# Audio tower on one core: late units and tail reordered, two xn by ScalarE, weight splits and additions moved between engines

**Profiler page.** The page is one execution under the profiler, slowest core; times in us unless marked ns, Lnnn a source line. Parts: engine busy times, 40 slices in busy tenths (PEclk is TensorE's granted clock), DMA queues, the critical chain, the costliest instruction groups (busy, mean ns, idle before and its releaser), DMA issues.

```text
span 157.2 us, 4441 instructions
## 1 busy us (share of the span) xinstructions
PE 147.4 (94%) x1701; PEld 124.0 (79%) x1704; DVE 104.4 (66%) x258; ACT 88.9 (57%) x210; POOL 76.4 (49%) x104
## 2 busy tenths in 40 slices
PE   7999998999999999999789999969999999999991
PEld 2478773787777888788577799948989999999980
DVE  2937978769566776678988557587766757466401
ACT  3484357345666764767540146567879769284411
POOL 8900003599699612237985229900489782341000
PEclk9999999999999999999999999999999999999999
DMA  5899916994000080000027000950034000000002
GB/s 152 275 407 355 374 75 178 374 370 147 8 0 4 4 250 21 4 4 4 4 23 250 0 4 11 322 201 0 2 143 128 0 2 4 0 0 0 4 0 83
DMA packets 10902, 16.47 MB, mean 105 GB/s; under 512 B 705, under 2 KB 6658, under 8 KB 10882
## 3 DMA queue, kind: packets, MB, share of 16 engines
q1 hardware_dynamic: 10592, 16.00, 30.0%
q10 hardware_dynamic: 290, 0.18, 0.4%
HBM read 15.86 MB, written 0.33 MB: 103 GB/s over the span
## 4 chain that ended last, share of the span: by engine, by line
PE 67%; ACT 9%; DVE 9%; POOL 7%; issue 5%; DVEq 0%; ACTq 0%
PE ps L384 9%; PE ps L385 7%; PE ps L386 7%; PE ps L754 4%; PE ps L751 4%; PE ps L752 4%; PE ps L518 4%; PE ps L471 4%; PE ps L618 3%; POOL exp_lo L1054 3%; PE ps L599 3%; ACT hid_hi L950 3%; PE ps L527 2%; POOL prob L1046 2%; PE ps L392 2%
## 5 line engine op out<-in xcount | busy, mean ns | idle before, releaser
L1054 POOL TENSOR_TENSOR exp_lo<-raw,exp_hi 128x512 fp32r<-128x512 f32 x26 | 34.2, 1341 | 20.6 <-ACT exp_hi L911 19.8
L950 ACT ACTIVATE hid_hi<-relu 128x320 fp32r<-128x320 f32 x32 | 14.9, 465 | 13.9 <-DVE relu L1386 10.5
L751 PE MATMUL ps<-hid_hi,exp_hi 128*128 128x320 f32 x64 | 20.3, 317 | 1.4 <-DVE hid_lo L1395 0.9
L384 PE MATMUL ps<-xT_hi,exp_hi 128*128 128x320 f32 (+2 forms) x66 | 20.7, 314 | 0.2
L385 PE MATMUL ps<-xT_lo,exp_hi 128*128 128x320 f32 (+2 forms) x66 | 20.3, 307 | 0.0
L386 PE MATMUL ps<-xT_hi,exp_lo 128*128 128x320 f32 (+2 forms) x66 | 20.2, 307 | 0.0
L754 PE MATMUL ps<-hid_hi,exp_lo 128*128 128x320 f32 x64 | 19.8, 309 | 0.0
L752 PE MATMUL ps<-hid_lo,exp_hi 128*128 128x320 f32 x64 | 19.8, 309 | 0.0
L911 ACT ACTIVATE exp_hi<-raw 128x512 fp32r<-128x512 f32 x32 | 19.0, 620 | 0.0
L1395 DVE TENSOR_TENSOR hid_lo<-ps,hid_hi 128x320 fp32r<-128x320 f32 x24 | 11.8, 492 | 7.8 <-ACT ps L951 7.6
L1046 POOL TENSOR_TENSOR prob<-prob,ssum 128x240 f32<-128x240 f32 x12 | 8.2, 684 | 14.8 <-DVE ssum L1244 14.8
(11 more groups left out here) (181 smaller groups left out, 361.4 us busy)
## 6 DMA issues: line engine op xcount, KB each, us to landing
raw<-in_W SPq DMA_DIRECT2D x16, 512.0 KB, 6.8
qkv_raw<-in_w_qkv SPq DMA_DIRECT2D x6, 512.0 KB, 10.9
w_s<-in_w SPq DMA_DIRECT2D x3, 640.0 KB, 7.6
raw<-in_w_out SPq DMA_DIRECT2D x1, 1024.0 KB
rows_s<-in_rows SPq DMA_DIRECT2D x1, 384.0 KB, 10.8
xw_s<-in_xw SPq DMA_DIRECT2D x1, 256.0 KB, 2.6
xw_s<-in_xw SPq DMA_DIRECT2D x1, 224.0 KB, 3.5
consts_s<-in_consts SPq DMA_DIRECT2D x1, 170.0 KB, 10.7
```

The source lines that it names most:

```text
L384: pe.matmul(dst, w_hi, x_hi, start=(start and i == 0), stop=False)
L751: pe.matmul(dst, w_hi, x_hi, start=False, stop=False)
L950: act.activation(hid_hi[:, n % (2 * HK), :], relu[:, n % (2 * HK), :], ACT.Square).then_inc(hid_high, 1)
L1054: pool.tensor_tensor(exp_lo[:, slot, a], raw[:, j % RAW_SLOTS, a], exp_hi[:, slot, a].bitcast(F32), ALU.subtract).then_inc(raw_low_pool, 1)
```

**Old kernel.**

- Three runs: 159.09, 162.07, 162.07 us
- Profiled execution: time, span: 159.03 us, 157.2 us
- PE matmul busy, weight loads: 147.4 us (94%), 124.0 us (79%)
- VectorE, ScalarE, GpSimd busy: 104.4 us (66%), 88.9 us (57%), 76.4 us (49%)
- Granted TensorE clock: 1.00
- PE busy in 70 to 80, 80 to 84, 100 to 110 us: 9.10 of 10, 3.33 of 4, 8.56 of 10 us
- Bytes moved: 16.47 MB, mean 105 GB/s

**Task.**

```python
h = _L0_tok_ref(x, ...)                                   # 64 x 5 tokens x 256
h = h + _L0_attn_ref(_layernorm(h), w_qkv, w_out, ...)    # 32 heads of 32, over the 5 tokens of a clip;
                                                          # ends with a layer norm (gamma, beta)
h = h + _L0_ffn_ref(_layernorm(h), Wg, W1, W2)            # 8 experts, the top 2 of the softmax of h @ Wg
# each expert: square(relu(t @ W1[e])) @ W2[e], weighted by its share and added up
```

**Patch.** Orders on all engines are changed; the arithmetic stays.

- GpSimd's addition of beta (`hb`) goes from before the first unit to units 4 to 6; its zeroing of the pads of `att` goes behind the bias parts. VectorE forms the rest of the last QKV piece after copying K instead of before.
- The output products of units 7 and 8 change places, and VectorE takes `attended` first in units 9 to 11. Output statistics of stack 0 are taken in unit 10.
- The rests of weight pieces: VectorE keeps three (3,1), (2,2), (2,3), all after the gates; GpSimd makes the others. Pieces (5,0) and (5,1) move from before the experts into the second expert.
- `xn` of stacks 0 and 1 is made by ScalarE as `h * rstd + shifted`, and GpSimd makes `shifted = -mean * rstd`.
- The gates' products are cut into `gate_high` and `gate_rest`, and the tail's orders on TensorE and VectorE change.

```diff
-TAIL_WARM = (2, 4, 2, 2)
+TAIL_WARM = (3, 2, 1)
...
-                  9: [("out", 2), ("out", 6)], 10: [("out", 5), ("out", 7)], 11: [("out", 8)]}
+                  9: [("out", 2), ("out", 6)], 10: [("out", 5), ("out", 8)], 11: [("out", 7)]}
...
-        split_after[7], split_after[8], split_after[9] = [(1, 0), (1, 1)], [(2, 0), (2, 1), (3, 0)], [(1, 2), (1, 3), (3, 1)]
-        split_after[10], split_after[11] = [(2, 2), (2, 3)], [(3, 2), (3, 3)]
-        late_first = {4: [(4, 0)], 5: [(4, 1)], 7: [(5, 0), (5, 1)]}
-        by_dve = [(1, 0), (2, 0), (3, 1), (2, 2), (2, 3), (5, 0)]
+        split_after[7], split_after[8], split_after[9] = [(1, 0), (1, 1)], [(2, 0), (2, 1)], [(3, 0), (1, 2)]
+        split_after[10], split_after[11] = [(3, 1), (2, 2)], [(1, 3), (2, 3), (3, 2), (3, 3)]
+        late_first = {4: [(4, 0)], 5: [(4, 1)]}
+        by_dve = [(3, 1), (2, 2), (2, 3)]
...
-            if e >= 2 and e + 3 < EXPERTS:
+            if e + 3 < EXPERTS:
                 late_after[e] += [(e + 4, 0), (e + 4, 1)]
... (TensorE: turn, tail, gates)
-                pe.wait_ge(xn_ready, STACKS * n + s + 1)
+                if n == 1 and s < STACKS - 1:
+                    pe.wait_ge(xn_act, s + 1)
+                else:
+                    pe.wait_ge(xn_ready, s + 1 if n == 0 else STACKS + 1)
...
+            out_project(UNITS - 2)
             pv(UNITS - 1)
-            out_project(UNITS - 2)
+            keep_warm(TAIL_WARM[0], ACC_BANK[0])
+            out_project(UNITS - 1)
             add_residual(0)
-            out_project(UNITS - 1)
             add_residual(1)
             turn(1, 0, TURN_BANK[0])
             pe.wait_ge(out_read, 2)
             keep_warm(TAIL_WARM[1], SHARE_BANK[0])
-            split_ready(STACKS + 1)
...
-            gate(0)
-            up(0, range(0, 1), 0, TILE)
+            gate_high(0)
+            add_residual(2)
+            gate_rest(0)
+            turn(1, 1, TURN_BANK[1])
             keep_warm(TAIL_WARM[2], UP_BANK[2])
-            turn(1, 1, TURN_BANK[1])
-            add_residual(2)
-            keep_warm(TAIL_WARM[3], UP_BANK[2])
             pe.wait_ge(out_read, STACKS)
             turn(1, 2, TURN_BANK[2])
-            split_ready(STACKS + 2)
-            gate(1)
-            split_ready(STACKS + 3)
-            gate(2)
+            gate_high(1)
+            up(0, range(0, 1), 0, TILE)
+            gate_rest(1)
+            gate_high(2)
+            gate_rest(2)
             up(0, range(0, 1), TILE, REAL)
... (ScalarE)
+            def normalized(s):
+                act.wait_ge(shift_ready, s + 1)
+                act.activation(xn[:, s, :], h[:, s, :], ACT.Identity, bias=shifted[:, s:s + 1], scale=rstd[:, 3, s:s + 1])\
+                   .then_inc(xn_act, 1)
             for s in range(STACKS):
+                if s < STACKS - 1:
+                    normalized(s)
                 turned(1, s, TURN_BANK[s])
... (GpSimd)
-            pool.wait_ge(h_ready, STACKS)
-            for s in range(STACKS):
+            def add_beta(s):
+                pool.wait_ge(h_ready, s + 1)
                 pool.tensor_tensor(hb[:, s, :], h[:, s, :], rows_s[:, ROW_BETA, :], ALU.add).then_inc(hb_ready, 1)
...
+                elif u < PIECES + STACKS:
+                    add_beta(u - PIECES)
...
+            def shift_by_mean(s):
+                pool.wait_ge(mv_ready[3], s + 1)
+                pool.tensor_scalar(var[:, 0, s:s + 1], mv[:, 2, s, 0:1], -1.0, 0.0, ALU.mult, ALU.add).then_inc(mean_turned, 1)
+                ln_root(3, s)
+                pool.wait_ge(mean_turned, s + 1)
+                pool.wait_ge(root[3], s + 1)
+                pool.tensor_tensor(shifted[:, s:s + 1], var[:, 0, s:s + 1], rstd[:, 3, s:s + 1], ALU.mult).then_inc(shift_ready, 1)
             ln_root(2, 0)
             ln_root(2, 1)
-            ln_root(3, 0)
-            ln_root(3, 1)
+            shift_by_mean(0)
             ln_root(2, 2)
+            shift_by_mean(1)
             ln_root(3, 2)
... (VectorE)
-            rest_qkv(5)
...
             k_copy(before_units)
+            rest_qkv(5)
...
             for u in range(UNITS):
+                if u >= 9:
+                    attended(u - 2)
                 top(u)
                 shift(u)
...
-                if u >= 2:
+                if 2 <= u < 9:
                     attended(u - 2)
-                if u == UNITS - 1:
-                    out_stats(0)
...
-                for j, piece in split_after[u - 1] if 8 <= u <= 10 else []:
-                    if not for_pool(j, piece):
-                        split(j, piece)
-            out_mean(0)
+                if u == UNITS - 2:
+                    out_stats(0)
+                    out_mean(0)
             centred(0)
+            attended(UNITS - 2)
             turn_probs(UNITS - 1)
-            attended(UNITS - 2)
             out_stats(1)
             out_mean(1)
+            centred(1)
             residual(0)
+            attended(UNITS - 1)
             residual_moments(0)
-            centred(1)
-            attended(UNITS - 1)
             residual(1)
-            residual_moments(1)
-            normalize(3, 0)
             out_stats(2)
             out_mean(2)
             centred(2)
-            turned(1, 0, TURN_BANK[0])
+            residual_moments(1)
             residual(2)
             residual_moments(2)
-            normalize(3, 1)
+            turned(1, 0, TURN_BANK[0])
             normalize(3, 2)
...
```

More of the change, by code:

```diff
@@ L185, in build @@
         rstd = sb("rstd", [P, 4, STACKS])
+        shifted = sb("shifted", [P, STACKS])
         stats = sb("stats", [P, STACKS, 6])
@@ L234, in build @@
         gate_split, zeros_ready = sem("gate_split"), sem("zeros_ready")
+        mean_turned, shift_ready, xn_act = sem("mean_turned"), sem("shift_ready"), sem("xn_act")
         rope_part, rope_y = sem("rope_part"), sem("rope_y")
@@ L664, in _ @@
                 fill(fill_b[u])
-            keep_warm(TAIL_WARM[0], ACC_BANK[0])
             def add_residual(s):
@@ L711, in up, with gate_pairs, gate_high, gate_rest @@
                         mm.then_inc(up_mm, 1)
-            def gate(s):
+            def gate_pairs(s):
                 a = slice(TILE * s, TILE * (s + 1))
-                product(pe, ps[0:TILE, SHARE_BANK[0], EXPERTS * s:EXPERTS * (s + 1)],
-                        [((xT_hi[:, k, a], xT_lo[:, k, a]), (gate_hi[:, k, :], gate_lo[:, k, :]))
-                         for k in range(KC)]).then_inc(gate_mm, 1)
+                return (ps[0:TILE, SHARE_BANK[0], EXPERTS * s:EXPERTS * (s + 1)],
+                        [((xT_hi[:, k, a], xT_lo[:, k, a]), (gate_hi[:, k, :], gate_lo[:, k, :])) for k in range(KC)])
+            def gate_high(s):
+                pe.wait_ge(xT_high, STACKS + s + 1)
+                product_high(pe, *gate_pairs(s))
+            def gate_rest(s):
+                pe.wait_ge(xT_low, STACKS + s + 1)
+                product_rest(pe, *gate_pairs(s)).then_inc(gate_mm, 1)
             def turn_roots():
@@ L929, in _ @@
                 follow(fill_b[u])
+                if u == UNITS - 1:
+                    attended(u)
                 for j, piece in split_after[u]:
                     split(j, piece)
-            attended(UNITS - 1)
+            def normalized(s):
+                act.wait_ge(shift_ready, s + 1)
+                act.activation(xn[:, s, :], h[:, s, :], ACT.Identity, bias=shifted[:, s:s + 1], scale=rstd[:, 3, s:s + 1])\
+                   .then_inc(xn_act, 1)
             for s in range(STACKS):
+                if s < STACKS - 1:
+                    normalized(s)
                 turned(1, s, TURN_BANK[s])
@@ L1019, in _ @@
             pool.tensor_copy(sel_s[:], pick_s[:, :, None].broadcast_to([P, EXPERTS, P])).then_inc(sel_ready, 1)
+            pool.wait_ge(ld_rows, 16)
+            b_row = rows_s[:, ROW_BOUT, :]
+            pool.wait_ge(sel_ready, 1)
+            pool.wait_ge(bout_ready, 1)
+            pool.tensor_copy(bout_rl[0:1, :], b_row[0:1, :]).then_inc(bout_ready, 1)
+            pool.tensor_copy(bout_hi[32:33, :], b_row[32:33, :]).then_inc(bout_ready, 1)
+            pool.wait_ge(bout_ready, 3)
+            pool.tensor_tensor(bout_rl[32:33, :], b_row[32:33, :], bout_hi[32:33, :].bitcast(F32), ALU.subtract).then_inc(bout_ready, 1)
+            pool.wait_ge(bout_ready, 4)
             pool.wait_ge(qkv_low, len(piece_order))
@@ L1025, in _ @@
             ms.then_inc(att_zero, 1)
[L1027 to L1035, removed]
-            pool.wait_ge(h_ready, STACKS)
-            pool.wait_ge(bout_ready, 4)
-            for s in range(STACKS):
+            def add_beta(s):
+                pool.wait_ge(h_ready, s + 1)
+                pool.wait_ge(bout_ready, 4)
                 pool.tensor_tensor(hb[:, s, :], h[:, s, :], rows_s[:, ROW_BETA, :], ALU.add).then_inc(hb_ready, 1)
@@ L1082, in _ @@
             pool.wait_ge(root_split, 2)
-            for j, piece in (it for some in (split_after[11], *late_first.values()) for it in some):
```

(8 more changed lines are left out.)

**After the run.** Faster: a run takes 0.7% less time than it did.

Over 20 executions of each, the changed kernel has a median of 159.22 us (157.17 to 162.92) and the kernel before 159.38 us (158.39 to 162.07); the ratio of the undisturbed executions is 0.993, 95% interval 0.9903 to 0.9957, about 1.1 us faster. One thing is needed to read this number: the ratio leaves out the longest executions of both kernels, for the changed kernel those of 160.5 us and more, in which the granted TensorE clock falls in the tail (mean 0.965 to 0.967), and still counts four with a shorter fall (158.21 to 159.32 us, 0.978 to 0.983) beside seven at 0.999 or 1.000 (157.17 to 157.72 us).

A forecast was written before the change was run, and what follows sets the result against it. With TensorE 94% busy with matmuls, only its holes and the chains behind them could be won back: 0.6 + 0.2 + 0.4 + 1.0 = 2.2 us off 159.03, less what coincides, about 157.2 us, between 155.0 and 159.8.

The forecast's parts named there:

- Early, 0.6 us: TensorE's waits for K's copy (0.28 us) and first probabilities (0.34 us) go once additions and a weight rest move: 0.6 us.
- Late units, 0.2 us: GpSimd's chain of splits and last normalizations hardly moves; VectorE's lighter load may give 0.2 us.
- Tail, 0.4 us: Gates' end hangs on third stack; ScalarE takes two normalizations off VectorE, gates' higher parts run sooner: 0.4 us allowed.
- Experts, 1.0 us: First expert's scaling starts about 1.5 us sooner; ScalarE's two splits in the second give back about 0.5: gain 1.0 us.
- The rival that the forecast named: Tail: GpSimd's longer chain delays third root over a microsecond, eating the gains, leaving 159 to 160 us; no separate chance.

**Why the prediction was right in its direction and wrong in its sum.**

The forecast was 157.2 us (155.0 to 159.8), 1.8 us under the 159.03 us of the profiled execution: four terms, 0.6 early, 0.2 in the late units, 0.4 in the tail and 1.0 in the experts, make 2.2 us, less something for what coincides. The median of 159.22 us lies in the range, near its upper end, and the measured gain is 1.1 us (ratio 0.993). The main cause of the difference is that the experts gained nothing: the stretch from the first to the fourth product of the shares (TensorE's products that spread an expert's shares over the tokens; between these it works on the first two experts) takes 13.91 us against 13.85 before, at the full clock in both. The second cause is that the clock fell in the tail in part of the executions.

- **Early, 0.6 us: right.** The waits for K and for the first probabilities went away; between the first transpose and the third unit's maximum the changed kernel is 0.56 us shorter (19.30 against 19.86), and with GpSimd's additions, the pads and the last QKV rest moved alone, the kernel before becomes 0.60 us shorter there (19.26) and its ratio is 0.9971 (0.9942 to 0.9999).
- **Late units, 0.2 us: too small.** The forecast had GpSimd's chain of normalizations and weight splits hardly move. From the third unit's maximum to the last unit's `pv` (the product of probabilities and values) 0.71 us came out (34.22 against 34.93). GpSimd does make two splits after each of three normalizations, but the normalizations became shorter. Before, three of them took 0.93, 0.93 and 1.03 us while VectorE made a split of its own; after, each takes 0.59 us. Two of the three, from GpSimd's timeline before:

```profile
72.70 0.93 POOL L1046 TENSOR_TENSOR prob<-prob,ssum 128x240 f32<-128x240 f32 x1 [1.10 <-DVE ssum L1244]
...
76.08 1.03 POOL L1046 TENSOR_TENSOR prob<-prob,ssum 128x240 f32<-128x240 f32 x1
```

  That alone does not make the gain: with the new placement of the splits and the old orders, the last `pv` starts only 0.10 us earlier and runs in two pieces. TensorE's rows point to VectorE's order. Before, the last two `pv` waited for VectorE's low part of the attended unit before; in the changed kernel, where VectorE takes that part first in units 9 to 11, these waits are gone and one for the probabilities is left (before, then changed):

```profile
78.50 0.61 PE L618 MATMUL ps<-probT,v_s 30*32 30x30 f32 x48 [0.80 <-DVE att_lo L1256]
...
81.00 0.61 PE L618 MATMUL ps<-probT,v_s 30*32 30x30 f32 x48 [0.54 <-DVE att_lo L1256]
```

```profile
76.89 0.62 PE L623 MATMUL ps<-probT,v_s 30*32 30x30 f32 x48 [0.42 <-DVE probT L1283]
```

  That order was not tried by itself, so the cause of the 0.71 us stays open.
- **Tail, 0.4 us: right in size.** From the last `pv` to the maximum of the gates it is 9.88 us against 10.31, though an output product that stood behind the last `pv` now stands ahead of it. The third root is still the last thing that the third stack's `xn` waits for (0.99 us); that `xn` starts 7.05 us behind the last `pv` instead of 7.39. Which of the moves in the tail gave this was not tried.
- **Experts, 1.0 us: this step failed.** The forecast let VectorE start 1.5 us sooner and took off 0.5 us for the two splits by ScalarE in the second expert. VectorE's first scaled relu in fact starts 2.17 us sooner, counted from the first product of the shares (0.42 us behind it instead of 2.59). But two things eat it. First, the early start puts VectorE's first low parts (the subtractions that make the second part of a square) beside GpSimd's weight splits, and two of them take 1.10 and 1.18 us instead of 0.49: 1.30 us, which the sum did not have. Second, the two splits by ScalarE (it rounds a piece of a later expert's weights, and GpSimd then makes the rest) cost 0.92 us and not 0.5: the first of them holds the second expert's last square by 0.47 us, and GpSimd's share of that same piece then runs beside the last low part, which takes 0.96 us instead of 0.49. TensorE waits 1.03 us there: counted from the first product of the shares, its last product of a high part before that wait is 0.85 us earlier than in the kernel before, and the one behind the wait 0.07 us later. 2.17 - 1.30 - 0.92 is nothing. From the changed kernel's timelines at the full clock:

```profile
92.42 7.84 POOL L1076 TENSOR_TENSOR exp_lo<-raw,exp_hi 128x512 fp32r<-128x512 f32 x5 [0.79 <-DVE croot_rl L1431]
...
98.01 1.10 DVE L1425 TENSOR_TENSOR hid_lo<-relu,hid_hi 128x320 fp32r<-128x320 f32 x1 [0.50 <-ACT relu L972]
...
99.43 1.18 DVE L1425 TENSOR_TENSOR hid_lo<-relu,hid_hi 128x320 fp32r<-128x320 f32 x1
...
105.37 0.61 ACT L922 ACTIVATE exp_hi<-raw 128x512 fp32r<-128x512 f32 x1
105.89 0.45 ACT L971 ACTIVATE hid_hi<-relu 128x320 fp32r<-128x320 f32 x1
...
106.73 0.96 DVE L1425 TENSOR_TENSOR hid_lo<-relu,hid_hi 128x320 fp32r<-128x320 f32 x1 [0.75 <-ACT relu L972]
```

  The second part is shown by experiment: with both splits moved behind the second expert's last square, the wait disappears, the stretch takes 12.98 us instead of 13.88, and the kernel is about 1 us faster (ratios 0.9835 and 0.9901 on one chip, both with six more dummies in the tail). The experiment does not part the held square from the longer low part. The split placement alone, put into the kernel before, has the same wait and gains nothing that can be measured (0.9985, up to 1.0007).

  The first part was not undone by an edit, but another execution of the changed kernel shows it. Its clock had fallen in the tail and was back at 1.00 when the experts began; the shares came later there, and GpSimd's five splits ended, at 102.87 us, when VectorE's first low part had only just begun:

```profile
94.87 8.00 POOL L1076 TENSOR_TENSOR exp_lo<-raw,exp_hi 128x512 fp32r<-128x512 f32 x5 [0.79 <-DVE croot_rl L1431]
...
102.75 0.49 DVE L1425 TENSOR_TENSOR hid_lo<-relu,hid_hi 128x320 fp32r<-128x320 f32 x1 [0.50 <-ACT relu L972]
```

  There the stretch takes 12.61 us, 1.30 us less than 13.91. With ScalarE's two splits behind the last square as well, and the same fall of the clock, it takes 11.68 us: 2.17 us less than the 13.85 before, which is the whole of the earlier start. Both costs together thus account for the gain that did not come.
- **The clock: not foreseen.** The forecast had no term for it. The changed kernel issues six dummy matmuls in its tail where the kernel before issues ten, and TensorE is busy for 3.01 to 3.12 of the 4 us from 80 us on, against 3.33 before, and then has the small products of the gates. 0.69 us of what is missing there is one wait for the first stack's `xn`, which ScalarE now makes behind GpSimd's `shifted`. In 15 of the 24 executions of the changed kernel with a recorded clock, the mean fell to between 0.965 and 0.983; in 34 executions of the kernel before that ran beside the experiments, one fell as low as 0.985. In the profiled one the clock was 0.50, the level of 1.2 GHz, from 87 to 96 us, and the span was 158.6 us against 155.1 us at the full clock. In the ratio this costs 0.46 us: the seven executions at the full clock average 157.46 us, the eleven that the ratio counts 157.92 us. With six more dummies, on another chip, no execution of 13 fell below 0.987 (seven of them with the two splits moved as well), and the ratio with the dummies alone is 0.9901; that the dummies did it and not the chip is likely, but not shown, since the changed kernel without them did not run on that chip beside them. The kernel before with only its early part changed, and so with the old tail, had two falls in ten executions (0.983 and 0.984), so the kernel before may have stood close to this already. The Trainium skill, "TensorE: Matmul & The Clock Gate", Part 1, calls it a gate whose "default state is throttled, and activity releases the throttle"; the trace of the fall agrees, with a half clock behind the emptiest stretch of its tail, but that does not tell when it falls: nine of the 24 executions of the same program kept the clock, and with the splits alone, TensorE busy for 2.81 of the 4 us from 80 us on, all ten kept 1.00. What sets off the fall stays open.

The sum at the full clock is then 0.56 + 0.71 + 0.43 = 1.70 us; less the 0.46 us of the clock it is 1.24 us, inside the 0.7 to 1.5 us of the ratio's interval. The times agree: the seven executions at the full clock average 1.67 us less than the 159.13 us of the kernel before without its longest executions (those of 161 us and more). That this comes near the 1.8 us of the forecast is luck: the late units gave 0.5 us more than forecast and the experts 1.1 us less. The rival that the forecast named, a third root pushed back by GpSimd's longer chain, did not come: the third stack's `xn` starts 0.34 us sooner behind the last `pv`.

**What to carry to other kernels.**

A piece of work taken out of one hole has to be followed to where it lands: here two splits left the first expert's start and made a longer wait in the second, and moving them behind the last square was worth about as much (about 1 us) as the whole measured gain. Before an engine's work is moved earlier, look at what the other engines run at the new time, since an operation's duration in the old place need not hold in the new one. And when dummy matmuls are taken out, read the granted clock of many executions, not of one: the median can stay where it was while the best executions become faster.

**What the runs showed of the hardware that was not expected.**

- VectorE's subtraction of two SBUF tiles of 128x320 takes 0.49 us alone and 0.96 to 1.18 us beside GpSimd's splits: in the trace at the full clock, each of the three long ones ends 0.35 us behind the end of the split that GpSimd was running when it began. GpSimd's product of 128x240 takes 0.59 us alone and 0.93 to 1.03 us beside a split by VectorE. Later in the experts the same subtraction, now with one operand in PSUM, stays at 0.49 us beside GpSimd's splits:

```profile
110.08 5.05 POOL L1076 TENSOR_TENSOR exp_lo<-raw,exp_hi 128x512 fp32r<-128x512 f32 x4 [1.24 <-ACT exp_hi L922]
...
110.72 0.49 DVE L1425 TENSOR_TENSOR hid_lo<-ps,hid_hi 128x320 fp32r<-128x320 f32 x1 [0.35 <-ACT ps L972]
```

  The Trainium skill, "SBUF — State Buffer", section "Who interferes with whom", says that a VectorE instruction with two inputs from SBUF contends with a GpSimd instruction that reads SBUF, and one with at most one such input does not. The trace agrees on both counts: 0.96 to 1.18 us beside the splits with both inputs in SBUF, 0.49 us with one of them in PSUM.
- The clock fell without a long hole: the longest idle time of TensorE in the tail of that trace is 0.69 us. The same program kept the clock in other executions with the same holes, so one trace does not tell whether a tail is safe.
